# Second attention of a four-layer kernel: peaks as rows of the stacks, stacks loaded by pairs, programs written out

## Chip, cores and metric

The kernel runs on one core of a Trainium2 chip. The metric is device time in microseconds (us) from launch to end; less is better. A profiled execution records every instruction of the engines: TensorE (PE, and PEld for its weight loads), VectorE (DVE), ScalarE (ACT), GpSimd (POOL) and SyncE (SP), and the packets of the 16 DMA engines.

## The reference

Four layers work on `x` of 8 batches x 256 tokens x 128 features in f32, each with a layer norm ahead and its input added behind: an attention of 16 heads that keeps the largest 27 scores of a query, a mixture of 16 experts, a full attention with rotary positions, and a two-layer perceptron. The change is in the third, which computes, for each batch and head of 8 features:

```
q, k, v = (x @ Wq.T + bq), (x @ Wk.T + bk), (x @ Wv.T + bv)     # 16 heads of 8
q, k = rope(q), rope(k)
attn = softmax(q @ k.T / sqrt(8), axis=-1)                       # 256 x 256
out  = (attn @ v) @ Wo.T + bo
```

## The kernel before

The second attention runs 32 iterations (`ITERS`): 8 batches of 4 groups, 4 heads (`JH`) to a group. Queries and keys are f32. So that products of bf16 give f32 accuracy, each is split into three bf16 parts, and a product of two f32 vectors of 8 becomes one of 72 rows (`STACK` = 3 x 3 x 8): a *stack* of the queries holds each query part three times, a stack of the keys all three parts for each. The parts are made by ScalarE (`part`) and GpSimd (`leave`), stored to DRAM (`store_part`, six DMAs of 64 KB per batch), and read back into the stacks (`load_stack`, four DMAs per iteration: three of 24 rows x 2 KB for the queries and one of 72 rows x 2 KB for the keys). Stacks lie in `ring`, in 8 slots (`SLOTS1`) of 4 heads for queries and 8 for keys; rows 64 to 127 are cleared beforehand, so products run over 128 rows. SyncE does all of this in one queue: for each batch its stores, a wait until they have landed, then four loads. A load waits until its slot is free (`st_done` of the iteration 8 before), and until the load two before it has landed (`stack_in`).

An iteration computes, spread over several steps of each engine:
1. `scores1` (L998): the scores of 4 heads, 8 products in two halves; VectorE takes the maxima of the rows (`max_half`, L1353).
2. `split_peaks` on GpSimd splits the maxima into three bf16 parts; `turn_peaks` (L1032) turns them to 12 rows (`PEAKS` = 3 parts x 4 heads) by 256 queries in PSUM; ScalarE copies them to `pkT` (`save_pkT`, L659).
3. `turned_scores`, per head: a product of 512 columns of `sel` and `pkT` (L1010) writes minus the head's maxima, and two of 256 columns (L1013) add the turned scores; `exps` on ScalarE (L650) takes the exponential.
4. `sum_values` (L1045) multiplies by the values into one half of a bank, ScalarE saves it (`save_ot`, L715), `turn_back` (L1055) turns it back, VectorE divides (`reciprocals`, `contexts`).

`ps_o`, to which `sum_values` adds, and `ps_pkT` are the halves of one PSUM bank. In step `it` TensorE works on the scores of iteration `it`, the peaks of `it - 1`, the turned scores of `it - 2`, the values of `it - 3` and the turning back of `it - 4`. TensorE and VectorE have their first 6 iterations written out and the rest in a program loop (`Fori`), which takes slots and buffers from registers; ScalarE and GpSimd have stretches of both. ScalarE makes the parts of batches 2 to 7 beside the iterations: those of batches 2 and 3 at the end of iterations 2 to 7, of 4 and 5 in 10 to 15, of 6 and 7 in 18 to 23.

Ahead of this, each expert's weights pass through `ring`; behind it VectorE clears rows 64 to 127 of the slots again (`clear_slot`, L1558).

Of the kernel before, what the change touches and what calls it, by code (L numbers as in the profile page):

```python
# [12 lines left out]
P = 128  # L13
# [32 lines left out]
SLOTS1 = 8  # L46
PEAKS = PARTS * JH
UT = JH * KT
CANDS = KEEP - 7
# [3 lines left out]
def build(nc, x, w0, bqk0, bv0, bo0, gate, w1, w2, w5, bqk1, bv1, bo1, ffw1, ffb1, ffw2, ffb2,  # L53
          ident_d, cos_d, sin_d, triu_d, rev_d, spill_d, sel_d, out):

    with ExitStack() as ctx:
# [77 lines left out]
        pt1 = [pt_sb[:].rearrange("p a b k n -> p (a b) k n"), e_sb[:].rearrange("p a (b k) n -> p (a b) k n", k=KT)]  # L134
        sel_f = e_sb[0:PEAKS, 0, 0:2, :].rearrange("p u n -> p (u n)").rearrange("p (j n) -> p j n", j=JH)
        recip = sb("recip", [P, KT, JH])
# [74 lines left out]
        part_made, left_made, parts_out, stack_zeroed = (pair(n) for n in ("part_made", "left_made", "parts_out", "stack_zeroed"))  # L211
        stack_in = [pair("stack_in0"), pair("stack_in1")]
        stored = sem("stored")

# [25 lines left out]
        ps_o = ps[:, 6, 0:SEQ]  # L240
        ps_pkT = ps[0:PEAKS, 6, SEQ:2 * SEQ]
        ps_ctx = ps[:, 7, 0:SEQ]

# [26 lines left out]
        PARTS_AT = {1 + n: piece for n, piece in enumerate(PIECES[2 * PARTS:])}  # L270
        SETUP = 9
        ROUTE, SLOT = 8, 8
        NORMS = {"qkv0": 0, "gates": 1, "qkv1": 2, "mlp": 3}

# [6 lines left out]
        def left_of(L, b):  # L281
            return left[L][:, :, tokens(b % 2)]

        def unit_back(h, p, j, n):
# [14 lines left out]
        def _(sp):  # L299
# [8 lines left out]
            load_x(1)  # L308
            for dst, src in ((bv_b[0][:], bv0.partition_broadcast(P)), (sel_f, sel_d), (bo_b[0][:], bo0.partition_broadcast(P))):
                sp.dma_start(dst, src).then_inc(consts_in, 16)  # L310
# [9 lines left out]
            def load_stack(L, it):  # L320
# [8 lines left out]
                for a in range(PARTS):  # L329
# [5 lines left out]
                    .then_inc(stack_in[L][it % 2], 16)  # L335

            def load_batch(L, b):

                for a in range(PARTS):
                    store_part(L, b, a)  # L340
                sp.wait_ge(parts_out[L], 16 * 2 * PARTS * (b + 1))
                for g in range(GROUPS):
                    load_stack(L, b * GROUPS + g)

# [53 lines left out]
        def _(pool):  # L398
# [120 lines left out]
            def serve1():  # L519
                pool.wait_ge(q_saved[1], CHUNKS)  # L520
                pool.wait_ge(v_saved[1], TILES)
                pool.wait_ge(setup_dve, 2)

                def step(h, p):
                    if since(h, p, LAG):
                        stage_v(1, 2 * h + p - LAG)
                    split_peaks(1, h, p)

                step(0, 0)
                step(0, 1)  # L530
                for c in range(1, CHUNKS):
                    start = (c - 1) * ITERS // CHUNKS + 2
                    for n in range(2 * PARTS):
                        step((start + n) // 2, (start + n) % 2)
                        if n % PARTS < PARTS - 1:
                            leave(1, 2 * c + n // PARTS, n % PARTS)
                    for t in range(c - 1, CHUNKS if c == CHUNKS - 1 else c):
                        add_bias(2, t, bo_b[1])
                    with pool.Fori(start // 2 + PARTS, ITERS // 2 if c == CHUNKS - 1 else start // 2 + 4) as h:
# [14 lines left out]
            pool.wait_ge(setup_done, 3)  # L554
            pool.wait_ge(consts_in, 16 * 3)
            pool.wait_ge(v_saved[0], TILES)
# [36 lines left out]
        def _(act):  # L593
# [59 lines left out]
            def save_pkT(L, h, p):  # L653

                it = 2 * h + p
                act.wait_ge(peaks_T[L], it + 1)
                if since(h, p, LAG):
                    act.wait_ge(st_done[L], JH * (it - LAG + 1))
                nc.scalar.activation(pkT[0:PEAKS, p, :], ps_pkT, ACT.Copy).then_inc(pkT_saved[L], 1)  # L659

# [58 lines left out]
            def attention1():  # L719
# [10 lines left out]

                def last(it):
                    step(it // 2, it % 2)

                for it in range(2):
                    last(it)
                for c in range(1, CHUNKS):
                    start = (c - 1) * ITERS // CHUNKS + 2
                    for n in range(2 * PARTS):
                        last(start + n)
                        part(1, 2 * c + n // PARTS, n % PARTS)  # L740
                    with act.Fori(start // 2 + PARTS, ITERS // 2 if c == CHUNKS - 1 else start // 2 + 4) as h:
                        step(h, 0)
                        step(h, 1)
                for it in range(ITERS, ITERS + LAG):
                    last(it)
                save_rowsT("out1", 0)
# [83 lines left out]
        def _(pe):  # L830
# [156 lines left out]
            def scores1(h, p, hp):  # L987

                it = 2 * h + p
                if hp == 0:  # L990
                    pe.wait_ge(stack_in[1][p], 16 * 4 * (h + 1))
                if since(h, p, 1):
                    pe.wait_ge(max_done, 2 * it + hp - 1)
                dst = ps_scores(hp)
                for jj in range(2):
                    q, k = stacked(h, p, 2 * hp + jj)
                    for qt in range(KT):
                        mm = nc.tensor.matmul(dst[:, 2 * jj + qt, :], q[:, qt * P:(qt + 1) * P], k, start=True, stop=True)  # L998
                mm.then_inc(scores_done[1], 1)

            def turned_scores(L, h, p, j):

                n = JH * (2 * h + p) + j
                if j == 0:
                    pe.wait_ge(pkT_saved[L], 2 * h + p + 1)
                if j >= 2 or since(h, p, 1):
                    pe.wait_ge(pt_done[L], n - 1)
                q, k = stacked(h, p, j)
                out = ps[:, 4 + j % 2, :]
                nc.tensor.matmul(out.rearrange("p (a n) -> p a n", a=KT), sel[:, j, :],  # L1010
                                 pkT[:, p, :].unsqueeze(1).to_broadcast([P, KT, SEQ]), start=True, stop=False, skip_group_check=True)
                for kt in range(KT):
                    mm = nc.tensor.matmul(out[:, kt * SEQ:(kt + 1) * SEQ], k[:, kt * P:(kt + 1) * P], q,  # L1013
                                          start=False, stop=(L == 1 and kt == KT - 1), skip_group_check=True)
                if L == 0:
# [7 lines left out]
            def turn_peaks(L, h, p):  # L1023
# [5 lines left out]
                if since(h, p, LAG + L):  # L1029
                    pe.wait_ge(ot_saved[L], it - LAG + 1 - L)  # L1030
                for qt in range(KT):
                    mm = nc.tensor.matmul(ps_pkT[:, qt * P:(qt + 1) * P], pk[:, p, :, :, qt].rearrange("p a j -> p (a j)"), ident_b[:],  # L1032
                                          start=True, stop=True)
# [64 lines left out]
            def attention1():  # L1098
                def step(h, p):
# [9 lines left out]
                    if live(v[0]):  # L1109
                        if live(k[0]):  # L1110
                            pe.wait_ge(pkT_saved[1], 2 * k[0] + k[1] + 1)
                        sum_values(1, *v)
                    if live(t[0]):
                        turn_back(1, 2 * t[0] + t[1])

                for it in range(6):
                    step(it // 2, it % 2)
                with pe.Fori(3, ITERS // 2) as h:
                    step(h, 0)
                    step(h, 1)  # L1120
                step(ITERS // 2, 0)
                pe.wait_ge(pkT_saved[1], ITERS)
                for it in range(ITERS + 1, ITERS + LAG):
                    step(it // 2, it % 2)
# [100 lines left out]
        def _(dve):  # L1225
# [204 lines left out]

            def attention1():
                def step(h, p):
                    max_half(h, p, 0)
                    max_half(h, p, 1)
                    t = back(h, p, LAG + 2)
# [4 lines left out]
                for it in range(6):  # L1440
                    step(it // 2, it % 2)
                with dve.Fori(3, ITERS // 2) as h:
                    step(h, 0)
                    step(h, 1)
                for it in range(ITERS - LAG - 2, ITERS - 2):
# [70 lines left out]
            dve.wait_ge(weights_in, 16 * 3)  # L1516
            dve.wait_ge(consts_in, 16 * 3)
            dve.wait_ge(setup_done, 2)
# [5 lines left out]
            dve.wait_ge(setup_dve, 5)  # L1524
            nc.vector.tensor_copy(sel[0:PEAKS], sel_f).then_inc(setup_dve, 1)
            nc.vector.tensor_copy(ident_b[:], ident[:]).then_inc(setup_dve, 1)
# [138 lines left out]
```

## Time and profile before

| | |
|---|---|
| median of 3 runs | 927.92 us (925.8 to 929.47) |
| the profiled execution | 935.35 us |
| its span, first to last instruction | 933.5 us |
| mean granted TensorE clock | 0.908 of 2.4 GHz |
| busy: PE, DVE, ACT, POOL | 698.3, 706.4, 576.7, 432.6 us |
| second attention | about 693 to 879 us |

Busy shares are means over stages with different limits. Stages follow one another: the first attention to about 580 us, the experts to 650, then the second attention with its projections, and the perceptron from 879 on. In the rows below, "x" counts instructions, and `<-` names what ended an engine's idle time.

### The profile page before, as it was taken

How to read it: one execution, taken by the hardware profiler on the slowest of the kernel's cores; microseconds unless marked ns; L12 is line 12 of the kernel's file. 1: busy time of each engine (PE TensorE's matmuls, PEld its weight loads, DVE VectorE, ACT ScalarE, POOL GpSimd, SP SyncE). 2: the span in 40 equal slices, each digit the busy share in tenths (PEclk: the TensorE clock that was granted, in tenths of full speed). 3: DMA queues.
4: the chain of work that ended last, by engine and by line, in shares of the span. 5: the costliest groups of instructions: out<-in, count | busy, mean ns of one | idle time of the engine just before them, and what ended most of it. 6: DMA issues, size and time to landing. Idle time of an engine off the chain costs nothing.

```text
span 933.5 us, 17798 instructions
## 1 busy us (share of the span) xinstructions
PE 698.3 (75%) x4889; PEld 404.7 (43%) x4936; DVE 706.4 (76%) x2398; ACT 576.7 (62%) x1693; POOL 432.6 (46%) x739
## 2 busy tenths in 40 slices
PE   6567778787677776877787765297365999998877
PEld 3233434344344444444344433297133544454545
DVE  6599999999999999999999993145475555555452
ACT  5577878888687887777877872022143656565521
POOL 3255646474564764636565366240755423241130
PEclk9798988989899998899988998599597999999989
DMA  2233010010000100100010101162102222221001
GB/s 77 74 122 101 22 41 17 18 39 14 27 30 19 38 26 26 31 17 24 21 50 24 41 29 58 39 201 66 45 29 75 75 74 74 73 86 58 1 12 34
DMA packets 46952, 44.96 MB, mean 48 GB/s; under 512 B 4748, under 2 KB 34444, under 8 KB 46872
## 3 DMA queue, kind: packets, MB, share of 16 engines
q1 hardware_dynamic: 44568, 37.74, 13.0%
q0 software_dynamic: 2304, 6.29, 2.3%
q8 instruction: 33, 0.54, 0.2%
q14 instruction: 47, 0.39, 0.1%
HBM read 33.01 MB, written 11.01 MB: 47 GB/s over the span
## 4 chain that ended last, share of the span: by engine, by line
DVE 39%; PE 21%; DMA 11%; ACT 8%; issue 8%; POOL 6%; SPq 6%; POOLq 0%; DVEq 0%; ACTq 0%
DVE rest L1290 8%; DVE top L1285 6%; DMA ring<-parts_d 6%; DVE top L1271 6%; DVE top L1278 6%; DVE top L1296 5%; ACT sign L669 5%; SPq L330 4%; DMA parts_d<-hT 2%; PE ps L1045 2%; PE ps L978 2%; PE ps L1169 2%; SPq L318 2%; PE ps L926 2%; POOL xn_all L572 2%
## 5 line engine op out<-in xcount | busy, mean ns | idle before, releaser
L431 POOL TENSOR_SCALAR drop<-s_sb,thr 128x256 bf16<-128x256 f32 x256 | 230.6, 920 | 164.6 <-DVE thr L1345 164.5
L669 ACT ACTIVATE sign<-s_sb,top 128x256 bf16<-128x256 f32 x512 | 253.3, 496 | 44.8 <-DVE top L1271 43.3
L978 PE MATMUL ps<-sign,far_b 128*128 128x512 bf16 x209 | 86.2, 412 | 87.3 <-DVE top L1296 69.3
L1353 DVE TENSOR_REDUCE row_max<-ps 128x4 f32<-128x1024 f32 x64 | 78.3, 1224 | 57.6 <-PE ps L998 55.8
L979 PE MATMUL ps<-ones_b,low_b 128*128 128x512 bf16 x256 | 104.1, 407 | 17.6 <-ACT sign L669 15.5
L1010 PE MATMUL ps<-pkT,sel 128*128 128x512 bf16 x256 | 102.2, 399 | 19.3 <-ACT pt_sb L650 11.3
L1271 DVE MAX8 top<-s_sb 128x8 f32<-128x256 f32 x256 | 95.5, 417 | 19.5 <-ACT s_sb L679 19.1
L1290 DVE MATCH_REPLACE8 rest<-top,ps 128x256 f32<-128x256 f32 x256 | 105.6, 420 | 0.0
L983 PE MATMUL ps<-ring 128*128 128x256 bf16 x512 | 104.9, 289 | 0.0
L1013 PE MATMUL ps<-ring 128*128 128x256 bf16 (+1 forms) x512 | 104.0, 286 | 0.0
L1296 DVE MAX8 top<-rest 128x8 f32<-128x256 f32 x256 | 99.3, 421 | 0.0
L1285 DVE MAX8 top<-ps 128x8 f32<-128x256 f32 x256 | 96.8, 422 | 3.1 <-PE ps L983 3.0
L1278 DVE MAX8 top<-ps 128x8 f32<-128x256 f32 x256 | 95.6, 417 | 1.9 <-PE ps L983 1.9
L669 ACT ACTIVATION_READ_ACCUMULATOR sign<-s_sb,top 128x1 f32 x512 | 95.6, 187 | 0.0
L978 PEld LDWEIGHTS ps<-sign,far_b 128*128 128x128 bf16 x256 | 26.1, 102 | 135.3 <-ACT sign L669 67.5
L983 PEld LDWEIGHTS ps<-ring 128*128 128x128 bf16 x512 | 52.8, 103 | 69.6 <-issue 15.9
L679 ACT ACTIVATE s_sb<-ps 128x512 f32<-128x512 f32 x128 | 73.7, 576 | 6.7 <-PE ps L968 5.3
L659 ACT ACTIVATE pkT<-ps 12x256 bf16<-12x256 f32 x64 | 23.7, 370 | 86.8 <-PE ps L1032 86.7
L650 ACT ACTIVATE pt_sb<-ps 128x512 f32<-128x512 f32 x128 | 71.9, 587 | 4.7 <-PE ps L1013 4.4
L439 POOL COPY v_st<-v_all 128x72 f32<-128x72 f32 (+1 forms) x64 | 16.1, 251 | 126.6 <-PE ps L1045 126.6
L650 ACT ACTIVATE e_sb<-ps 128x512 f32<-128x512 f32 x128 | 71.7, 586 | 4.9 <-PE ps L1019 3.4
L1013 PEld LDWEIGHTS ps<-ring 128*128 128x128 bf16 (+1 forms) x512 | 51.4, 100 | 37.7 <-issue 9.4
(160 smaller groups left out, 1276.4 us busy)
## 6 DMA issues: line engine op xcount, KB each, us to landing
ring<-parts_d SPq DMA_DIRECT2D x192, 48.0 KB
ring<-parts_d SPq DMA_DIRECT2D x64, 144.0 KB
parts_d<-hT SPq DMA_DIRECT2D x96, 64.0 KB, 2.5
ring<-in_w SPq DMA_DIRECT2D x16, 256.0 KB, 3.0
ring<-in_w POOLq DMA_DIRECT2D x16, 256.0 KB, 3.9
dispatched<-zero_rows SPq DMA_DIRECT2D x1, 1280.0 KB, 8.3
xg<-dispatched SPq DMA_DIRECT2D x4, 320.0 KB, 5.1
expert_out<-y_sb SPq DMA_DIRECT2D x16, 80.0 KB, 2.4
```

The lines of the kernel that those rows point to most:

```text
L431: ins = nc.gpsimd.tensor_scalar(drop[:, j, qt, :], s_sb[:, p, u, :], thr[:, p, u:u + 1], None, ALU.is_lt)
L650: nc.scalar.activation(pt1[p][:, j].rearrange("p a n -> p (a n)"), ps[:, 4 + j % 2, :], ACT.Exp, scale=SCALE)\
L669: ins = nc.scalar.activation(sign[:, r, j % 2, qt, :], s_sb[:, p, u, :], ACT.Sign, scale=-1.0, bias=top[:, p, u, 8 * r + 7:8 * r + 8], acc ...
L978: nc.tensor.matmul(out, far_b[:], sign[:, r, j % 2].rearrange("p q n -> p (q n)"), start=True, stop=False, skip_group_check=True)
L979: nc.tensor.matmul(out.rearrange("p (a n) -> p a n", n=P), low_b[:], ones_b[:].unsqueeze(1).to_broadcast([P, JH, P]), start=False, stop=Fa ...
L983: mm = nc.tensor.matmul(out[:, qt * SEQ:(qt + 1) * SEQ], q[:, qt * P:(qt + 1) * P], k, start=False, stop=(qt == KT - 1), skip_group_check= ...
L1013: mm = nc.tensor.matmul(out[:, kt * SEQ:(kt + 1) * SEQ], k[:, kt * P:(kt + 1) * P], q, start=False, stop=(L == 1 and kt == KT - 1), skip_g ...
L1271: ins = nc.vector.max(top[:, p, u, 0:8], s_sb[:, p, u, :])
L1278: ins = nc.vector.max(top[:, p, KT * j + qt, 8:16], ps_rebuilt[0][:, qt * SEQ:(qt + 1) * SEQ])
L1285: nc.vector.max(top[:, p, KT * j + qt, 16:24], ps_rebuilt[1][:, qt * SEQ:(qt + 1) * SEQ]).then_inc(last_step[j], 1)
L1290: nc.vector.match_replace(rest[:, qt, :], top[:, p, KT * j + qt, 16:24], ps_rebuilt[1][:, qt * SEQ:(qt + 1) * SEQ], NEG)\
L1296: nc.vector.max(top[:, p, KT * j + qt, 24:32], rest[:, qt, :]).then_inc(last_done if qt else third_read, 1)
```

## The change

The maxima no longer go through a product with `sel`. They are written into rows 96 to 107 of the query stacks, for each of the 4 heads the same 12 rows, two heads by ScalarE and two by VectorE; rows 96 to 107 of the key stacks hold the selection (minus one in the three rows of the head, else zero), written there once, when a slot is cleared. The two products of `turned_scores` over 128 rows then subtract the maxima, and `scores1` takes rows 0 to 95 only. `sum_values` and the next `turn_peaks` now also wait for VectorE's copy (`peaks_stacked`). From iteration 2 on a load brings two iterations, with four DMAs of twice the size. All loops over iterations are written out.

```diff
+PEAK_ROWS = slice(96, 96 + PEAKS)
+SCORE_ROWS = 96
...
+        ps_peaks = ps[PEAK_ROWS, 6, SEQ:2 * SEQ]
...
+        LOADS = [(0, 1), (1, 1)] + [(it, 2) for it in range(2, ITERS, 2)]
+        LOAD_DMAS = 4
...
+        def peak_rows(it, hp):
+            row = it % SLOTS1 * JH + hp * JH // 2
+            return stack[PEAK_ROWS, row:row + JH // 2, :]
...
+            def load_groups(n):
+                it, size = LOADS[n]
+                if it + size > SLOTS1:
+                    sp.wait_ge(st_done[1], JH * (it + size - SLOTS1))
+                if n >= 2:
+                    sp.wait_ge(stack_in[1][n % 2], 16 * LOAD_DMAS * (n // 2))
+                b, g = it // GROUPS, it % GROUPS
+                row, rows = it % SLOTS1 * JH, size * JH
+                ts = slice(g * JH * SEQ, (g + size) * JH * SEQ)
+                for a in range(PARTS):
+                    sp.dma_start(stack[a * STACK // PARTS:(a + 1) * STACK // PARTS, row:row + rows, :],
+                                 parts_d[b, 0, a, :, ts].unsqueeze(0).to_broadcast([PARTS, HD, rows * SEQ])).then_inc(stack_in[1][n % 2], 16)
+                row += SLOTS1 * JH
+                sp.dma_start(stack[0:STACK, row:row + rows, :],
+                             parts_d[b, 1, :, :, ts].rearrange("a d n -> (a d) n").unsqueeze(0).to_broadcast([PARTS, PARTS * HD, rows * SEQ]))\
+                    .then_inc(stack_in[1][n % 2], 16)
...
             def save_pkT(L, h, p):
...
+                if L:
+                    nc.scalar.activation(peak_rows(it, 0), ps_peaks.unsqueeze(1).to_broadcast([PEAKS, JH // 2, SEQ]), ACT.Copy).then_inc(pkT_saved[1], 1)
...
             def scores1(h, p, hp):
...
-                        mm = nc.tensor.matmul(dst[:, 2 * jj + qt, :], q[:, qt * P:(qt + 1) * P], k, start=True, stop=True)
+                        mm = nc.tensor.matmul(dst[:, 2 * jj + qt, :], q[0:SCORE_ROWS, qt * P:(qt + 1) * P], k[0:SCORE_ROWS], start=True, stop=True)
...
             def turned_scores(L, h, p, j):
...
+                if L and j == 2:
+                    pe.wait_ge(peaks_stacked, 2 * h + p + 1)
...
-                nc.tensor.matmul(out.rearrange("p (a n) -> p a n", a=KT), sel[:, j, :],
-                                 pkT[:, p, :].unsqueeze(1).to_broadcast([P, KT, SEQ]), start=True, stop=False, skip_group_check=True)
+                if L == 0:
+                    nc.tensor.matmul(out.rearrange("p (a n) -> p a n", a=KT), sel[:, j, :],
+                                     pkT[:, p, :].unsqueeze(1).to_broadcast([P, KT, SEQ]), start=True, stop=False, skip_group_check=True)
...
             def turn_peaks(L, h, p):
...
+                if L and since(h, p, 1):
+                    pe.wait_ge(peaks_stacked, it)
...
             def attention1():
...
                         if live(k[0]):
                             pe.wait_ge(pkT_saved[1], 2 * k[0] + k[1] + 1)
+                            pe.wait_ge(peaks_stacked, 2 * k[0] + k[1] + 1)
                         sum_values(1, *v)
...
-                for it in range(6):
+                for it in range(ITERS + 1):
                     step(it // 2, it % 2)
-                with pe.Fori(3, ITERS // 2) as h:
-                    step(h, 0)
-                    step(h, 1)
...
             def attention1():
+                def stack_peaks(it):
+                    dve.wait_ge(peaks_T[1], it + 1)
+                    dve.wait_ge(pkT_saved[1], it + 1)
+                    nc.vector.tensor_copy(peak_rows(it, 1), ps_peaks.unsqueeze(1).to_broadcast([PEAKS, JH // 2, SEQ])).then_inc(peaks_stacked, 1)
+
                 def step(h, p):
                     max_half(h, p, 0)
+                    k, t = back(h, p, 1), back(h, p, LAG + 2)
+                    if live(k[0]):
+                        stack_peaks(2 * k[0] + k[1])
                     max_half(h, p, 1)
...
             def clear_slot(e):
-                for w in (w1_ring, w2_ring):
-                    nc.vector.memset(w[STACK // 32 * 32:P, e % RING], 0.0).then_inc(stack_zeroed[1], 1)
+                rows, row = slice(STACK // 32 * 32, P), (SLOTS1 + e % RING) * JH
+                nc.vector.memset(w1_ring[rows, e % RING], 0.0).then_inc(stack_zeroed[1], 1)
+                nc.vector.tensor_copy(stack[rows, row:row + JH, :].rearrange("p j (a n) -> p j a n", n=P),
+                                      sel[rows].unsqueeze(2).to_broadcast([P - rows.start, JH, SEQ // P, P])).then_inc(stack_zeroed[1], 1)
```

Beside these: `sel` is loaded and cast a second time into rows 96 to 107 at the start (one more DMA of 24 KB, one more copy), and ScalarE's and GpSimd's iterations are written out too, with the parts, the leftovers and the bias additions after the same iterations as before.

## Rows read from the trace of the kernel before

**Rows 1.** Busy time by stage: us, each engine busy (x), PEclk, DMA share, GB/s.
```profile
100.00:200.00 100.00, 77.71 (x543) 41.66 (x552) 96.88 (x363) 82.14 (x272) 54.68 (x83) 0.91 0.09 27
...
773.00:793.00 20.00, 18.30 (x154) 9.75 (x153) 10.33 (x16) 11.42 (x25) 7.63 (x23) 1.00 0.22 74
```

**Rows 2.** The chain of waits from 736 to 880 us: start, us, what.
```profile
by line: DMA ring<-parts_d 24.7%; SPq L330 13.8%; PE ps L998 9.3%; DMA parts_d<-hT 8.7%; PE ps L1045 8.7%; PE ps L1010 6.6%; SPq L318 6.3%; PE ps L1013 5.9%; issue 4.5%; PE ps L1055 2.3%; PE ps L1032 2.1%; SPq L333 1.9%; ACT ot_sb L715 0.6%
...
851.27 0.79 PE ps L998 x4
...
878.59 0.60 ACT rowsT L598
```

**Rows 3.** SyncE's queue in order of time: start us, us, line, transfer, count.
```profile
714.93 2.23 SPq L330 DMA_DIRECT2D ring<-parts_d  x3
...
778.48 2.23 SPq L330 DMA_DIRECT2D ring<-parts_d  x3
...
786.88 2.13 SPq L330 DMA_DIRECT2D ring<-parts_d  x3
...
793.74 3.77 SPq L318 DMA_DIRECT2D parts_d<-hT  x6
...
800.92 2.23 SPq L330 DMA_DIRECT2D ring<-parts_d  x3
...
842.29 2.23 SPq L330 DMA_DIRECT2D ring<-parts_d  x3
```

**Rows 4.** Two windows of 1 us in one load cycle, columns as in rows 1.
```profile
780.00:781.00 1.00, 1.00 (x10) 0.70 (x8) 0.43 (x2) 0.57 (x2) 0.76 (x5) 1.00 0.16 57
...
790.00:791.00 1.00, 0.96 (x18) 0.43 (x16) 0.81 (x1) 0.02 (x1) 0.00 (x0) 1.00 0.20 76
```

**Rows 5.** Timeline of a written-out iteration of the second attention.
```profile
727.70 0.38 PE L1010 MATMUL ps<-pkT,sel 128*128 128x512 bf16 x1
...
727.96 0.38 ACT L715 ACTIVATE ot_sb<-ps 128x256 f32<-128x256 f32 x1 [1.21 <-PE ps L1055]
...
728.13 0.38 PE L1010 MATMUL ps<-pkT,sel 128*128 128x512 bf16 x1
...
728.24 0.62 ACT L623 ACTIVATE hT<-s_sb 128x512 bf16<-128x512 f32 x1
...
729.20 1.23 DVE L1353 TENSOR_REDUCE row_max<-ps 128x4 f32<-128x1024 f32 x1 [0.84 <-PE ps L998]
...
729.71 0.36 ACT L659 ACTIVATE pkT<-ps 12x256 bf16<-12x256 f32 x1
...
730.87 1.07 PE L1045 MATMUL ps<-pt_sb,v_st 128*32 128x256 f32 x16
...
732.14 0.38 PE L1010 MATMUL ps<-pkT,sel 128*128 128x512 bf16 x1
```

**Rows 6.** Timeline of an iteration inside the program loop.
```profile
860.40 0.38 PE L1010 MATMUL ps<-pkT,sel 128*128 128x512 bf16 x1
...
865.46 0.38 PE L1010 MATMUL ps<-pkT,sel 128*128 128x512 bf16 x1
```

**Rows 7.** Groups by line and shape, whole span: count | busy us, mean ns | idle.
```profile
L650 ACT ACTIVATE e_sb<-ps 128x512 f32<-128x512 f32 x128 | 71.7, 586 | 4.9 <-PE ps L1019 3.4 <-PE ps L1013 0.7
...
L1558 DVE MEMSET ring<- 64x512 f32 x16 | 7.8, 485 | 2.0 <-issue 1.0 <-PE ps L1178 0.6
...
L1496 DVE TENSOR_TENSOR x_sb<-x_sb,ps 128x512 f32<-128x512 f32 x8 | 5.5, 682 | 4.6 <-PE ps L870 4.6
```

**Rows 8.** The page's DMA issues: count, KB each, median us to landing.
```profile
parts_d<-hT SPq DMA_DIRECT2D x96, 64.0 KB, 2.5
```

**Rows 9.** What SyncE's queue waited for, 690 to 880 us: total, times, longest.
```profile
SPq L318 <- ACT hT L623: 1.1, 2, 0.7
```

**Rows 10.** Timeline of TensorE while its granted clock was low.
```profile
712.84 0.61 PE L1010 MATMUL ps<-pkT,sel 128*128 128x512 bf16 x1
...
713.67 0.63 PE L1010 MATMUL ps<-pkT,sel 128*128 128x512 bf16 x1
```

More of the change, by code:

```diff
@@ L270, in build @@
         PARTS_AT = {1 + n: piece for n, piece in enumerate(PIECES[2 * PARTS:])}
-        SETUP = 9
+        PARTS1_AT = {(c - 1) * ITERS // CHUNKS + 2 + n: (2 * c + n // PARTS, n % PARTS) for c in range(1, CHUNKS) for n in range(2 * PARTS)}
+        BIAS_AT = {8: 0, 16: 1, 24: 2, 25: 3}
+        SETUP = 10
         ROUTE, SLOT = 8, 8
+        LOADS = [(0, 1), (1, 1)] + [(it, 2) for it in range(2, ITERS, 2)]
+        LOAD_DMAS = 4
+        LOAD_OF = {it: n for n, (it, size) in enumerate(LOADS)}
         NORMS = {"qkv0": 0, "gates": 1, "qkv1": 2, "mlp": 3}
@@ L341, in load_batch @@
                 sp.wait_ge(parts_out[L], 16 * 2 * PARTS * (b + 1))
-                for g in range(GROUPS):
-                    load_stack(L, b * GROUPS + g)
+                if L:
+                    for n in range(len(LOADS)):
+                        if LOADS[n][0] // GROUPS == b:
+                            load_groups(n)
+                else:
+                    for g in range(GROUPS):
+                        load_stack(0, b * GROUPS + g)
             sp.wait_ge(stack_zeroed[0], 2)
@@ L527, in step @@
                     split_peaks(1, h, p)
[L529 to L539, printed above, removed]
-                        step(h, 0)
-                        step(h, 1)
+                for it in range(ITERS):
+                    step(it // 2, it % 2)
+                    if it in PARTS1_AT and PARTS1_AT[it][1] < PARTS - 1:
+                        leave(1, *PARTS1_AT[it])
+                    if it in BIAS_AT:
+                        add_bias(2, BIAS_AT[it], bo_b[1])
                 for it in range(ITERS - LAG, ITERS):
@@ L729, in step @@
                         save_ot(1, 2 * v[0] + v[1])
-                def last(it):
+                for it in range(ITERS + LAG):
                     step(it // 2, it % 2)
[L734 to L745, printed above, removed]
+                    if it in PARTS1_AT:
+                        part(1, *PARTS1_AT[it])
                 save_rowsT("out1", 0)
@@ L989, in scores1 @@
                 it = 2 * h + p
-                if hp == 0:
-                    pe.wait_ge(stack_in[1][p], 16 * 4 * (h + 1))
+                if hp == 0 and it in LOAD_OF:
+                    n = LOAD_OF[it]
+                    pe.wait_ge(stack_in[1][n % 2], 16 * LOAD_DMAS * (n // 2 + 1))
                 if since(h, p, 1):
@@ L1438, in step @@
                         contexts(1, 2 * t[0] + t[1])
-                for it in range(6):
+                for it in range(ITERS):
                     step(it // 2, it % 2)
-                with dve.Fori(3, ITERS // 2) as h:
-                    step(h, 0)
-                    step(h, 1)
+                stack_peaks(ITERS - 1)
                 for it in range(ITERS - LAG - 2, ITERS - 2):
@@ L1524, in _ @@
             dve.wait_ge(setup_dve, 5)
-            nc.vector.tensor_copy(sel[0:PEAKS], sel_f).then_inc(setup_dve, 1)
+            for rows in (slice(0, PEAKS), PEAK_ROWS):
+                nc.vector.tensor_copy(sel[rows], sel_f[rows]).then_inc(setup_dve, 1)
             nc.vector.tensor_copy(ident_b[:], ident[:]).then_inc(setup_dve, 1)
```

22 lines of the change are left out of this document (11 added, 11 removed).

## The prediction, made before the change was run

> **What bounds the kernel now.** I read the windows by stage first. In the second attention (about 693 to 879 us) TensorE is busy 18.3 of 20 us at a granted clock of 1.00, and every other engine far less, so it looks like the bound [rows 1]. The chain of waits from 736 on says otherwise: the largest share, 24.7%, is DMA into `ring` (the stacks), 13.8% is SyncE issuing those loads, and with the stores of the parts (8.7% and 6.3%) SyncE's queue and its transfers hold more than half of the chain; TensorE's lines come in between [rows 2]. So two loops run side by side and almost match: the loads, and TensorE's iterations.
>
> The loop of the loads is read from SyncE's own rows. Batch 1's first load is issued at 714.93, batch 7's at 842.29: 127.36 us for six batches, 21.2 us each, 5.3 us per iteration [rows 3]. Inside one batch: first load at 778.48, the third only at 786.88, because it waits until the first has landed, the next batch's stores at 793.74, and its first load at 800.92, when those stores have landed [rows 3]. Bytes flow from 780, 1.5 us after the issue, at 57 GB/s while the queue is short, later at 76 GB/s with a DMA share of 0.20 [rows 4]. That is the share of about 3 of 16 engines, saturated: a batch is 4 x (3 x 48 + 144) KB = 1.18 MB, 15.5 us at 76 GB/s.
>
> The loop of TensorE: an iteration that is written out takes 732.14 - 727.70 = 4.44 us from its first selection product to the next one's [rows 5], an iteration inside the program loop 865.46 - 860.40 = 5.06 us [rows 6], where every address comes from registers.
>
> **The change, part by part.** *Selection products.* Four 512-column products per iteration go. Product to product with its two 256-column followers is 728.13 - 727.70 = 0.43 us [rows 5], half of it the 512 columns, so 4 x 0.215 = 0.86 us of TensorE per iteration.
>
> *Peaks as rows of the stacks.* ScalarE's copy grows from 12x256 to 12x512: a 128x512 copy of its takes 0.59 us [rows 7]. VectorE gets a copy of the same size from PSUM; the nearest row is an addition of 128x512 from PSUM, 0.68 us [rows 7]. It isn't free, since it stands in a new ring of waits: VectorE makes it between the two maxima of the iteration, after ScalarE's copy, and `sum_values` waits for it in the same iteration. Queued behind it: the second maximum on VectorE, and behind `sum_values` everything of TensorE's next iteration. Counted from an iteration's first turned product (0): ScalarE saves `ot_sb` at 727.96 - 727.70 = 0.26 for 0.38, then a part (18 of 32 iterations; it pushes the rest by about 0.5), two exponentials, and its peak copy starts at 729.71 - 727.70 = 2.0 with a part, 1.5 without [rows 5]. So it ends at 2.6 or 2.1. The first maximum starts 729.20 - 727.70 = 1.50 now, 1.07 without two selection products, and lasts 1.23: to 2.30 [rows 5]. VectorE's copy ends at 2.65 + 0.68 = 3.35 with a part, 2.35 + 0.68 = 3.05 without. With 0.07 of signalling `sum_values` and `turn_back` follow, 732.14 - 730.87 = 1.27 [rows 5]: an iteration of 4.7 us with a part, 4.4 without. The second turned products have gaps to fit in. So of the 0.86 us nearly all is given back to the new wait, and against 5.06 it is the written-out program that gains: 0.4 to 0.7 us per iteration. From below, without the new wait, it could be 4.44 - 0.86 = 3.6 us; from above, if all of the 0.68 came on top of 5.06, 5.7 us. I take 4.4 and 4.7.
>
> *Loads by pairs.* 4 DMAs of twice the size for two iterations; 68 instead of 128 issues in the stage. A batch has two loads, the third wait inside it disappears, and SyncE reaches the next batch's stores 5.9 us after its first load (eight issues; three take 2.23 us) instead of 15.3 [rows 3]. The bytes are the same. The row of 0.20 says that three engines carry them. The Trainium skill, "DMA: Bandwidth & Descriptors", section "Rules for kernel authors", says the same of the cause: a copy whose outermost dimension counts fewer than 16, such as a leading broadcast of 3, stays on that many engines; the trace's 0.20 agrees with 3/16, and by this rule a pair gets no more bandwidth than a single load. So a batch's cycle is 1.5 (issue to first bytes) + 15.5 (bytes; the 57 GB/s ramp goes, as an issue now brings twice the bytes) + 1.0 (the stores' share on these three engines, 24 KB each, behind the loads) + 0.5 (landing and next issue) = 18.5 us. In three of the six cycles something else is late next: the last part of batches 2, 4 and 6 is made by ScalarE at the end of iterations 4, 12 and 20, that is one iteration and 1.2 us after the previous batch's first iteration starts. That start is at 1.5 + 7.8 (a pair's bytes) + 0.9 = 10.2 us of the cycle; + 4.7 + 1.2 + 1.2 (two issues) + 2.5 (landing of a store [rows 8]) + 0.2 (next issue) = 20.0 us. Before, SyncE waited for a part hardly at all, 1.1 us in all [rows 9]. Six cycles: 3 x 18.5 + 3 x 20.0 = 115.5 instead of 127.4. TensorE needs 4 x 4.4 to 4 x 4.7 = 17.6 to 18.8 us per batch, just under it: the loads stay the bound, with little to spare. The bounds of this term: nothing below (the cycle stays 21.2), and 18.5 throughout.
>
> *Scores from 96 rows.* Columns and products are the same; no row shows a cost by rows. A product of 12 rows less would be nothing; I take nothing.
>
> *Programs written out.* Counted above. The first attention runs written out for 32 iterations; nothing in its windows stands out as waiting for code.
>
> *Outside the stage.* At the start one more small DMA and one 12x512 copy on VectorE; both lie beside the waits for the projections. In the mixture of experts one of two clearings per slot (0.485 us each [rows 7]) becomes a copy of 64x1024 bf16, between equal and twice that; VectorE has gaps there, and the last ones fall into the wait for the gathered rows. If that cover were gone: 8 x 0.5 = 4 us at most. I take nothing.
>
> **The sum**, against the profiled execution of 935.35 us (span 933.5; 0.8% above the median of 927.92, so I apply the difference to the median):
> - Batch 1's first load comes some 1.5 us earlier (no ramp in the third and fourth load): 713.4. Batch 7's: 713.4 + 115.5 = 828.9 instead of 842.29: -13.4 us.
> - Its first scores come 10.2 us after that instead of 851.27 - 842.29 = 9.0, as a pair must land whole [rows 2, 3]: +1.2.
> - From there to the end of the stage, 878.59 - 851.27 = 27.3 us now [rows 2]: four iterations at 4.4 instead of nearly 5, the drain as before: -2.
> - Two loops this close disturb each other, and the clock may fall now and then (below): I allow +3.
>
> Together -11.2 us: **917 us**, 1.2% faster.
>
> **The rivals.** *A: the pairs bring nothing.* The loads' cycle stays at 21.2 us, because the part or the landing sets it. For it: three saturated engines [rows 4]; by the skill's rule above it is what one expects if the ramp and the early stores are worth nothing. Against it: the bytes need only 15.5 of the 21.2 us. Then only the end of the stage gains: 2 us, 926 us.
>
> *B: TensorE's clock falls; slower than before.* Now TensorE is busy nearly throughout and has 1.00 [rows 1]. Without the selection products it idles in each iteration before `sum_values` and again for each pair. The first attention, busy 77.7 of 100 us, runs at 0.91, so 18% of it at 1.2 instead of 2.4 GHz [rows 1]. At the low level a selection product and its followers take 713.67 - 712.84 = 0.83 us [rows 10] against 0.43: everything of TensorE doubles. In the ring of waits that is the turned products and scores (0.86) and the sum with the turn (1.27): +2.1 us, an iteration of some 6.6. The Trainium skill, "TensorE: Matmul & The Clock Gate", section "HAM oscillation — how this bites in real kernels", tells of a loop that waits for DMA in each round and pays the low clock each time; by that rule the pairs' waits would cost more than their length, which this trace doesn't show yet, as the stage holds 1.00. With 14 us to lose (11.2 and the 3 allowed), 7 low iterations of 32 undo the change, 9 make it slower by 0.5%; half of them low cost 34 us: 948 us. At the first attention's 18%, 6 iterations, it would be about the same as before, 926 to 929.
>
> *C: the loads no longer bound it.* If parts come in time and the bytes flow faster in 4 KB rows than in 2 KB rows, TensorE's ring sets the pace: from iteration 2 at about 713.5, 18 x 4.7 + 8 x 4.4 = 119.8 to iteration 28, whose first scores, 0.43 later, come at 833.7 instead of 851.27 [rows 2], and 2 at the end: 19.5 us, 908 us.
>
> **How the numbers follow.** Forecast 0.56, range of its own 912 to 922; C 0.14; A 0.12; B 0.12, of which 0.04 at the mild end; a ring of waits longer than I count (5.7 us, then as slow as before or slower, 930 to 945) 0.06. About 0.5% (4.6 us) is what this kernel's measurement tells from no change, so faster means below 923.3, slower above 932.6. Faster: 0.56 + 0.14 and 0.02 of A and B: 0.72. Slower: 0.08 of B and 0.04 of the ring: 0.12. The same: 0.16. The range, 906 to 930, holds C with 2 us below it, the forecast and A with the bound of nothing gained by the pairs, and leaves out the harder half of B and of the long ring.
>
> **What would show it.** In the changed profile: 68 instead of 128 issues of loads after 690 us; batches' first loads 18.5 and 20 us apart in turn; a DMA share of 0.20 that runs on until the stores; TensorE waiting for `ring` once per batch; VectorE's copy of about 0.68 us ending just before `sum_values`, and TensorE idle there for 0.5 to 1 us; iterations of 4.4 to 4.7 us between waits. It is wrong if the share of a load is above 0.20 (more engines), if the clock of the stage is under 0.9, if iterations without a DMA wait take over 5 us, or if SyncE waits long for ScalarE's parts.

## The result and the profile after

The changed kernel takes 920.87 us (median of 8 runs, 917.9 to 923.96) where the kernel before takes 928.56 (8 runs beside them, 925.8 to 934.34): ratio 0.9919, 95% interval 0.9894 to 0.9944, that is 7.7 us less. Its profiled execution took 920.91 us, with a span of 919.1 and a mean granted clock of 0.909. The two spans differ by 14.4 us, more than the medians do, so first where that lies. Batch 0's first load, at 693.28 us before, is issued at 689.26: 4.0 us come from ahead of the stage, where the changed code is hardly met. They aren't the change's: the first experiment below, whose code up to there is that of the kernel before, issues that load at 689.77. From that load to ScalarE's first `rowsT` of the output projection the stage takes 864.56 - 689.26 = 175.3 us instead of 185.3 [rows 2]: 10.0 less. What follows differs by 0.4.

SyncE's queue after the change, where line 361 is a query part's load, 331 a part's store (start us, us, transfer, count):

```profile
689.26 2.25 SPq L361 DMA_DIRECT2D ring<-parts_d  x3
...
710.36 2.23 SPq L361 DMA_DIRECT2D ring<-parts_d  x3
...
716.26 11.68 SPq L331 DMA_DIRECT2D parts_d<-hT  x6
729.62 2.23 SPq L361 DMA_DIRECT2D ring<-parts_d  x3
...
748.74 2.23 SPq L361 DMA_DIRECT2D ring<-parts_d  x3
...
768.68 2.24 SPq L361 DMA_DIRECT2D ring<-parts_d  x3
...
774.66 6.42 SPq L331 DMA_DIRECT2D parts_d<-hT  x6
788.54 2.23 SPq L361 DMA_DIRECT2D ring<-parts_d  x3
...
826.82 2.23 SPq L361 DMA_DIRECT2D ring<-parts_d  x3
```

Batch 1's first load to batch 7's takes 116.46 us instead of 127.36 [rows 3], 19.4 a batch. The six store issues that took 3.77 us in a row now stretch over 11.68, because SyncE reaches them before the parts exist. Its waits from 690 us on say so (total, times, longest); before, the first, for stores to land, came to 18.2 us and the second, for parts, to 1.1 [rows 9]:

```profile
SPq L361 <- DMA parts_d<-hT: 33.5, 8, 7.4
SPq L331 <- ACT hT L652: 31.4, 12, 4.4
```

One window of 1 us while only a pair's bytes flow, and the same 20 us as in [rows 1] (columns as there):

```profile
784.00:785.00 1.00, 0.91 (x9) 0.57 (x6) 0.48 (x3) 0.87 (x3) 0.77 (x6) 1.00 0.18 74
...
773.00:793.00 20.00, 15.94 (x161) 9.21 (x154) 15.09 (x22) 13.22 (x27) 6.76 (x24) 1.00 0.23 81
```

A pair moves at a share of 0.18 and 74 GB/s, like a single load before [rows 4]: the rows are longer, the three engines are the same. TensorE's busy time in 20 us fell from 18.30 to 15.94 [rows 1], yet the clock is still 1.00.

An iteration, from one sum of values to the next (line 1072); 1038 is a turned product, 747 the copy of the sums, 652 a part, 689 and 1460 the two copies of the maxima, 1378 a row maximum:

```profile
735.43 0.60 PE L1038 MATMUL ps<-ring 128*128 128x256 bf16 x4
...
735.69 0.38 ACT L747 ACTIVATE ot_sb<-ps 128x256 f32<-128x256 f32 x1 [1.32 <-PE ps L1082]
735.97 0.62 ACT L652 ACTIVATE hT<-s_sb 128x512 bf16<-128x512 f32 x1
...
736.51 1.22 DVE L1378 TENSOR_REDUCE row_max<-ps 128x4 f32<-128x1024 f32 x1 [0.41 <-PE ps L1020]
...
737.59 0.59 ACT L689 ACTIVATE ring<-ps 12x512 bf16<-12x512 f32 x1
...
738.28 0.70 DVE L1460 CAST ring<-ps 12x512 bf16<-12x512 f32 x1 [0.55 <-ACT ring L689]
...
739.08 1.07 PE L1072 MATMUL ps<-pt_sb,v_st 128*32 128x256 f32 x16 [0.63 <-issue]
740.08 0.44 PE L1082 MATMUL ps<-ident,ot_sb 128*128 128x128 f32 x2
...
744.00 1.07 PE L1072 MATMUL ps<-e_sb,v_st 128*32 128x256 f32 x16 [0.62 <-issue]
...
748.41 1.07 PE L1072 MATMUL ps<-pt_sb,v_st 128*32 128x256 f32 x16 [0.63 <-issue]
```

739.08 to 744.00 holds a part: 4.92 us. 744.00 to 748.41 holds none: 4.41. VectorE, done with its maximum at 737.73, waits 0.55 us for ScalarE's copy, and the sum starts 0.1 us after VectorE's. "Issue" in front of the sum is TensorE standing there for that copy.

The chain of waits, from 736 to 870 us by line, and a piece of it in order of time (start us, us, what):

```profile
by line: issue 17.3%; PE ps L1072 15.9%; DMA ring<-parts_d 12.5%; DMA parts_d<-hT 11.3%; PE ps L1038 10.6%; PE ps L1020 6.8%; PE ps L1082 4.7%; SPq L361 3.2%; ACT e_sb L679 3.1%; ACT pt_sb L679 2.3%; ACT hT L652 2.0%; ACT ot_sb L747 1.6%; P
...
779.91 0.52 SPq L331
780.47 8.06 DMA parts_d<-hT
788.54 0.73 SPq L361
...
790.81 8.36 DMA ring<-parts_d
799.22 0.61 PE ps L1020 x4
```

SyncE and its transfers, more than half of this chain before [rows 2], are down to a good quarter. TensorE's ring of waits leads, and twice in this stretch the chain crosses over to the loads: a part, its store, 8.06 us until that has landed, a pair, 8.36 us, the scores.

### The profile page after: what moved, and what is told of

Its sections match the earlier page's. It is cut to its first block, busy times and chain, and to the rows that moved or that the text cites. A ratio compares the mean times of both kernels' runs of the same rounds, so it can differ in the third digit from the quotient of the medians.

```text
span 919.1 us, 16528 instructions
## 1 busy us (share of the span) xinstructions
PE 660.5 (72%) x4761; PEld 390.3 (42%) x4808; DVE 726.9 (79%) x2431; ACT 583.0 (63%) x1693; POOL 431.8 (47%) x739
## 4 chain that ended last, share of the span: by engine, by line
DVE 41%; PE 22%; issue 11%; ACT 11%; POOL 8%; DMA 6%; SPq 1%; DVEq 0%; ACTq 0%; POOLq 0%
DVE rest L1315 8%; DVE top L1310 7%; DVE top L1296 6%; DVE top L1303 6%; ACT sign L701 6%; DVE top L1321 5%; PE ps L1072 3%; DMA ring<-parts_d 2%; PE ps L1194 2%; PE ps L1038 2%; PE ps L1203 2%; DMA parts_d<-hT 2%; PE ps L999 2%; PE ps L947 2%; POOL xn_all L601 2%
## 5 line engine op out<-in xcount | busy, mean ns | idle before, releaser
L1004 PE MATMUL ps<-ring 128*128 128x256 bf16 x512 | 102.8, 284 | 0.0
L1038 PE MATMUL ps<-ring 128*128 128x256 bf16 x512 | 97.0, 287 | 6.0 <-ACT e_sb L679 3.5
L1004 PEld LDWEIGHTS ps<-ring 128*128 128x128 bf16 x512 | 52.2, 102 | 69.2 <-issue 15.1
L475 POOL COPY v_st<-v_all 128x72 f32<-128x72 f32 x64 | 16.1, 251 | 113.3 <-PE ps L1072 113.3
L1035 PE MATMUL ps<-pkT,sel 128*128 128x512 bf16 x128 | 51.9, 405 | 19.6 <-ACT pt_sb L679 11.7
L1044 PE MATMUL ps<-neg_b,drop 128*128 128x128 bf16 x512 | 54.2, 233 | 15.3 <-POOL drop L467 14.5
L1038 PEld LDWEIGHTS ps<-ring 128*128 128x128 bf16 x512 | 47.0, 101 | 38.6 <-issue 13.2
```

The lines of the kernel that those rows point to most:

```text
L1004: mm = nc.tensor.matmul(out[:, qt * SEQ:(qt + 1) * SEQ], q[:, qt * P:(qt + 1) * P], k, start=False, stop=(qt == KT - 1), skip_group_check= ...
```

## The experiments

Theory: two loops of nearly the same length run side by side, the loads and the ring of waits. The change shortened the loads' loop, by the pairs alone. The removed selection products are given back to the wait for VectorE's copy. Rivals: W, the gain is that the program loops went; S, it is the peaks as rows of the stacks; C, it is TensorE's clock.

All ratios are to the kernel before, run on the same chip beside them. "Cycles" is batch 1's first load to batch 7's, "stage" batch 0's first load to the point where TensorE begins to turn the result (`xn_all`) for the output projection; both from one profiled execution. From e6 on a batch's cycle is short and long in turn (in e6 14.8 and 23.6 us), as SyncE waits for late parts every second time; the six together show the pace.

| kernel | median us | ratio, 95% interval | cycles us | stage us |
|---|---|---|---|---|
| before | 928.56 | 1 | 127.36 | 184.66 |
| changed | 920.87 | 0.9919 (0.9894 to 0.9944) | 116.46 | 174.66 |
| e1 written out alone | 926.23 | 0.9982 (0.9956 to 1.0007) | 127.29 | 182.40 |
| e2 and pairs | 919.27 | 0.9903 (0.9868 to 0.9939) | 117.26 | 172.59 |
| e3 changed, single loads | 926.67 | 0.9982 (0.9958 to 1.0006) | 125.39 | 180.50 |
| e4 changed, other bank | 915.21 | 0.9873 (0.9837 to 0.9909) | 118.05 | 173.16 |
| e5 changed, part earlier | 918.10 | 0.9896 (0.9862 to 0.9931) | 116.57 | 173.04 |
| e6 changed, loads spread | 916.72 | 0.9859 (0.9825 to 0.9893) | 117.46 | 171.45 |
| e7 e5 and e6 | 910.08 | 0.9792 (0.9761 to 0.9823) | 108.28 | 164.45 |
| e8 e4, e5 and e6 | 900.11 | 0.9698 (0.9667 to 0.9728) | 102.49 | 154.47 |
| e9 e7 with selection products | 905.01 | 0.9748 (0.9711 to 0.9784) | 102.96 | 156.80 |
| e10 before, loads spread | 919.41 | 0.9900 (0.9867 to 0.9934) | 115.76 | 174.44 |

**e1: programs written out, alone.** In the kernel before, on each of four engines:

```diff
-                for it in range(6):
+                for it in range(ITERS):
                     step(it // 2, it % 2)
-                with dve.Fori(3, ITERS // 2) as h:
-                    step(h, 0)
-                    step(h, 1)
```

> The kernel before with only the second attention's programs written out on TensorE, VectorE, ScalarE and GpSimd; single loads, selection products and 128 score rows as before. Theory (the loop of the loads sets the pace, 21.2 us a batch, and the pairs shortened it): the cycle of a batch stays at 21 to 21.5 us, only the end of the stage gains, so 925 to 928 us, at most 2 us below the kernel before. Rival W (the gain of the change is that the program loops went): 920 to 922 us, and batches' first loads 19.5 us apart.

```profile
710.89 2.23 SPq L361 DMA_DIRECT2D ring<-parts_d  x3
...
838.18 2.23 SPq L361 DMA_DIRECT2D ring<-parts_d  x3
```

Cycles of 21.2 us, as before, and a time that can't be told from before's. W falls: iterations that are quicker between loads only wait longer for the next load (TensorE, from 715 to 860 us: 17.3 us instead of 8.2).

**e2: written out and by pairs.** As e1, with the changed kernel's `LOADS` and `load_groups`; selection products and 128 score rows stay.

> As the changed kernel (programs written out, loads by pairs), but with the selection products, the 12-row copy of the peaks and 128 score rows of the kernel before. Theory (the pairs bring the gain; what the removed products give is taken back by the wait for VectorE's copy): 917 to 922 us, the changed kernel's time within 3 us, cycles of 19 to 20 us. Rival S (the peaks as rows of the stacks bring the gain, by 0.86 us of TensorE per iteration): 924 to 928 us. Rival W: 920 to 922 as well, but then the run with written programs alone has it already.

The pairs alone bring e1 from 0.9982 to 0.9903, all that the full change gains. S falls. TensorE, with the products in, takes 746.77 - 742.48 = 4.29 us between loads (sums of values of two iterations):

```profile
742.48 1.07 PE L1064 MATMUL ps<-e_sb,v_st 128*32 128x256 f32 x16
...
746.77 1.07 PE L1064 MATMUL ps<-pt_sb,v_st 128*32 128x256 f32 x16
```

That is less than the changed kernel's 4.41 without them.

**e3: the changed kernel with single loads.**

```diff
-        LOADS = [(0, 1), (1, 1)] + [(it, 2) for it in range(2, ITERS, 2)]
+        LOADS = [(it, 1) for it in range(ITERS)]
```

> The changed kernel with single loads again: each iteration's four load DMAs by themselves, all else as changed. Theory: the cycle of a batch goes back to about 21 us, since the third load of a batch waits until the first has landed: 925 to 929 us. Rivals W and S (the gain is not the pairs): 919 to 923 us.

```profile
712.09 2.23 SPq L361 DMA_DIRECT2D ring<-parts_d  x3
...
837.48 2.23 SPq L361 DMA_DIRECT2D ring<-parts_d  x3
```

Cycles of 20.9 us, and the gain is gone. While single loads set the pace, the stacked peaks add nothing to e1 (both 0.9982).

**e4: the peaks in the bank of the contexts.** In the changed kernel two engines read the transposed peaks from the bank into which the sums of values are written, so the sum waits for both. In the other bank only the turning back has to:

```diff
-        ps_peaks = ps[PEAK_ROWS, 6, SEQ:2 * SEQ]
+        ps_peaks = ps[PEAK_ROWS, 7, SEQ:2 * SEQ]
...
+                if L and it >= LAG + 2:
+                    pe.wait_ge(ctx_done[1], it - LAG - 1)
...
+                        sum_values(1, *v)
+                    if live(t[0]):
                         if live(k[0]):
                             pe.wait_ge(pkT_saved[1], 2 * k[0] + k[1] + 1)
                             pe.wait_ge(peaks_stacked, 2 * k[0] + k[1] + 1)
-                        sum_values(1, *v)
-                    if live(t[0]):
                         turn_back(1, 2 * t[0] + t[1])
```

> The changed kernel with the transposed peaks in the free half of the PSUM bank of the contexts instead of that of the value sums. The value sums then wait for no copy of the peaks; only the turning back after them does. Theory (the ring scores, first maximum, ScalarE's copy, VectorE's copy, value sums, turning back sets the pace, and through late parts the loads too): the sums of an iteration (0.83 us) run beside the copies, iterations fall from 4.92 and 4.41 us to about 4.3 and 3.8, the parts come earlier, and six cycles take 111 to 113 us instead of 116.5: 914 to 917 us. Rival L (the loads alone set the pace, the ring waits for them anyway): 920 to 922 us, no change. Rival C (TensorE idles more and its clock falls): granted clock of the stage under 0.9, 922 us or more.

The time is as the theory had it, but not in the way it said. Iterations without a part fell to 4.20 us (852.34 - 848.14, two sums at the end of the stage), yet the cycles stayed, at 118.05:

```profile
836.79 0.61 PE L1020 MATMUL ps<-ring 96*128 96x256 bf16 x4 [1.84 <-DMA ring<-parts_d]
...
838.52 1.91 PE L1074 MATMUL ps<-e_sb,v_st 128*32 128x256 f32 x16
...
848.14 1.07 PE L1074 MATMUL ps<-e_sb,v_st 128*32 128x256 f32 x16
...
852.34 1.07 PE L1074 MATMUL ps<-pt_sb,v_st 128*32 128x256 f32 x16
```

TensorE now waits for a load in six places between 715 and 860 us, 13.5 us in all, where the changed kernel waits in three, 2.3 us. After five of the six the next sum takes 1.40 to 1.94 us instead of 1.07, and the granted clock is 0.91 to 0.95 in six of the seven 20-us windows from 720 to 860: part of what the ring gained went into waits and a lower clock, and the two aren't separated. A shorter ring doesn't pull the loads along: in this point rival L was right, and what was gained lies outside the cycles. The stage is 1.5 us shorter than the changed kernel's; the rest of the 0.5% isn't placed by these traces, and the two intervals overlap a little.

**e5: the part before the copy of the sums.** ScalarE waits 1.32 us in front of that copy; the part goes into this gap:

```diff
+                    if 2 * h + p in PARTS1_AT:
+                        part(1, *PARTS1_AT[2 * h + p])
                     if live(v[0]):
                         save_ot(1, 2 * v[0] + v[1])
...
-                    if it in PARTS1_AT:
-                        part(1, *PARTS1_AT[it])
```

> The changed kernel with ScalarE making a part before its copy of the value sums instead of after it: there ScalarE waits 1.3 us for TensorE, so the part should cost the ring of waits nothing. Iterations with a part fall from 4.92 to about 4.4 us and parts come 0.6 us earlier. Theory (two loops of the same length: the loads need 15.5 us of bytes and some 4 us of landing stores and issue, 19.3 us a batch, whatever TensorE does): cycles of 19.2 to 19.5 us, and 918 to 921 us, at most 3 us below the changed kernel. Rival R (late parts, and so the ring of waits, set the cycle): cycles of 18 to 18.5 us, 912 to 916 us.

```profile
767.87 1.07 PE L1072 MATMUL ps<-pt_sb,v_st 128*32 128x256 f32 x16 [0.63 <-issue]
767.97 0.63 ACT L652 ACTIVATE hT<-qk_all 128x512 bf16<-128x512 f32 x1
...
772.28 1.07 PE L1072 MATMUL ps<-e_sb,v_st 128*32 128x256 f32 x16 [0.63 <-issue]
```

An iteration with a part now takes 4.41 us, 0.5 less, and the cycles don't move: 116.57. Rival R falls; the loads need their 19.4 us by themselves.

**e6: the loads on more engines.** Another order of the stacks' rows puts the copies of a row beside each other, so that no load DMA begins with a dimension of 3:

```diff
-                for a in range(PARTS):
-                    sp.dma_start(stack[a * STACK // PARTS:(a + 1) * STACK // PARTS, row:row + rows, :],
-                                 parts_d[b, 0, a, :, ts].unsqueeze(0).to_broadcast([PARTS, HD, rows * SEQ])).then_inc(stack_in[1][n % 2], 16)
+                sp.dma_start(stack[0:STACK, row:row + rows, :],
+                             parts_d[b, 0, :, :, ts].rearrange("a d n -> (a d) n").unsqueeze(1).to_broadcast([PARTS * HD, PARTS, rows * SEQ]))\
+                    .then_inc(stack_in[1][n % 2], 16)
...
-                sp.dma_start(stack[0:STACK, row:row + rows, :],
-                             parts_d[b, 1, :, :, ts].rearrange("a d n -> (a d) n").unsqueeze(0).to_broadcast([PARTS, PARTS * HD, rows * SEQ]))\
-                    .then_inc(stack_in[1][n % 2], 16)
+                for a in range(PARTS):
+                    sp.dma_start(stack[a * STACK // PARTS:(a + 1) * STACK // PARTS, row:row + rows, :],
+                                 parts_d[b, 1, :, :, ts].rearrange("a d n -> d a n")).then_inc(stack_in[1][n % 2], 16)
```

> The changed kernel with the rows of the stacks in another order (the copies of a row next to each other), so that the outermost dimension of the load DMAs counts 24 or 8 instead of 3; same bytes, same four DMAs per load. Theory: the bytes of a pair land in 2 to 4 us instead of about 8, the stores no longer wait behind them, but the ring of waits holds the pace at 18 x 4.92 + 8 x 4.41 us between iterations 2 and 28, as long as the loads' 116 us: 917 to 921 us, no iteration waits for its loads. Rival E (the three engines are not what bounds the loads; the order changes nothing): landing of a pair still about 8 us, 920 to 922 us.

A window of 1 us in a load, and SyncE's waits for stores:

```profile
738.00:739.00 1.00, 1.00 (x17) 0.56 (x9) 0.68 (x2) 0.01 (x1) 0.39 (x2) 1.00 0.53 152
```

```profile
SPq L360 <- DMA parts_d<-hT: 11.1, 8, 1.5
```

Twice the rate, 152 GB/s instead of 74, and a share of 0.53: not three engines. The Trainium skill's rule on the outermost dimension ("DMA: Bandwidth & Descriptors", "Rules for kernel authors") is thereby borne out in both directions. SyncE waits 1.4 us for a batch's stores instead of 4.2 (33.5 / 8). Yet the cycles are as long as the changed kernel's (117.46): with the loads out of the way the ring holds the pace, at 4.93 and 4.42 us, and no product of TensorE waits for a load between 715 and 860 us. What is gained, 0.6%, a little more than forecast, lies outside the cycles; rival E falls by the rate, not by the time.

**e7: both.** e5 and e6 together.

> Both edits at once: loads on more engines, and the part before the copy of the value sums. Theory (two loops of the same length, so that only both shortened move the end): all iterations at 4.4 us, 26 x 4.41 = 115 us from iteration 2 to 28 instead of 125: 909 to 913 us. Rival E or R alone: no more than the better of the two single edits.

Against the changed kernel's 0.8% under before, e5 has 0.2 more, e6 0.6, both together 1.3; the cycles, which neither moved, fall by 8 to 9 us. That is the mark of two loops of equal length. It rests on the cycles: that 1.3 is more than 0.2 and 0.6 together is within what the intervals allow.

**e8: all three.** e4, e5 and e6 together.

> The two edits and the peaks in the bank of the contexts, so that the value sums wait for no copy. Theory: iterations at 4.2 us (as between two loads in the run with that bank alone), 26 x 4.2 = 109 us: 903 to 908 us. Rival C (a ring this short leaves TensorE idle in shorter stretches only, but the clock falls): granted clock of the stage under 0.9 and 912 us or more.

The fastest: 28 us, 3.0%, under before, and 3 us below the range that was forecast. Iterations take 4.19 us, as forecast:

```profile
744.45 1.07 PE L1074 MATMUL ps<-pt_sb,v_st 128*32 128x256 f32 x16
...
747.45 0.28 PE L1061 MATMUL ps<-ident_b,pk 128*12 128x128 bf16 x2 [0.69 <-POOL pk L500]
747.76 0.59 ACT L689 ACTIVATE ring<-ps 12x512 bf16<-12x512 f32 x1 [0.42 <-PE ps L1061]
748.46 0.70 DVE L1462 CAST ring<-ps 12x512 bf16<-12x512 f32 x1 [0.43 <-ACT ring L689]
748.64 1.07 PE L1074 MATMUL ps<-e_sb,v_st 128*32 128x256 f32 x16
```

Now GpSimd's splitting of the maxima, the turn, and the two copies one after the other are the ring; the sum no longer waits for them. Against e7 the cycles fall by 5.8 us and the stage by 10.0; what lies outside the cycles isn't placed. TensorE's clock was 1.00 in each 20-us window from 720 to 860: C falls for this run. In e1, e3, e4 and e5 three to seven of these seven windows lay below 1.00, down to 0.83 (one or two in e2, e6 and e7), and what that adds to their times isn't measured. It doesn't make their cycles: those of e1 are as long as those of the kernel before, whose windows all had 1.00.

**e9: the selection products, with the loads out of the way.** e7, but peaks and products as in the kernel before.

> Loads by pairs on more engines, part before the copy of the value sums, programs written out, but the selection products, the 12x256 copy of the peaks and 128 score rows of the kernel before. No load bounds the iteration any more, so this prices the part of the change that made the peaks rows of the stacks. Theory (the removed products are given back to the wait for VectorE's copy, and a little more): TensorE fills the iteration at 4.30 us, as between two loads in the run with written programs and pairs; 26 x 4.30 = 112 us against 115 for the same loads with stacked peaks: 905 to 909 us, 1 to 4 us under that run. Rival S (the stacked peaks gain 0.86 us per iteration once the loads are out of the way): 918 to 922 us.

The second window of [rows 1] (columns as there):

```profile
773.00:793.00 20.00, 20.00 (x191) 11.84 (x184) 13.34 (x20) 14.56 (x32) 8.75 (x28) 1.00 0.26 80
```

TensorE is busy for 20.00 of 20 us, and with 0.86 us more work per iteration it is still ahead of e7. As the change has them, the stacked peaks cost some 4 us with the loads out of the way; the intervals overlap a little, but the stage is 7.7 us longer (164.45 against 156.80), and S falls. With the other bank (e8) they may gain: the medians differ by 0.5%, but the intervals overlap and the stages, 156.80 and 154.47, are too close for one execution each.

**e10: the kernel before with the loads spread.** The edit of e6 in its `load_stack`, all else as before.

> The kernel before, with loops, single loads and selection products, and only its second attention's loads in the other row order, so that they run on 8 or more engines. Theory (loads at 21.2 us a batch and TensorE's program loop at some 5.0 us an iteration almost match): the pace falls to the program's, 4 x 5.0 = 20 us a batch, 918 to 922 us. Rival (the kernel before is bound by TensorE, busy 18.3 of 20 us, and not by the loads): 926 to 930 us.

One reordering of rows in the kernel before gives as much as the whole change (0.9900). The kernel before was bound by its loads, although TensorE was busy 18.30 of 20 us [rows 1].

## Why the prediction came out as it did

It gave 917 us, 1.2% less; 0.8% was measured, 920.87, inside the forecast's own range. In the traces, term by term:

- **Cycles: near in the sum, partly by luck.** 116.46 us against 115.5. But there were no cycles of 18.5 and 20.0 in turn; all six lay between 18.9 and 19.9. The step that failed is the cycle set by bytes, "1.5 + 15.5 + 1.0 + 0.5 = 18.5": the three without a late part took 19.1, 19.9 and 18.9 us. In the one of 19.9, from 768.68 to 788.54, bytes flow from 770 to 788, 18 us where 15.5 + 1.0 was counted, and the last store, issued by 780.47, lands only 8.06 us later, at their end. The three with a late part took 19.3, 19.9 and 19.4 instead of 20.0. There the last store was issued 17.0 to 17.6 us after the first load (counted: 17.3), and the next load followed 1.7 to 2.4 us later (counted: 2.7). So one kind was counted too short and the other too long, and the errors cancel in part. Bytes and part end nearly together there: e5, which made the parts earlier, didn't shorten the cycles, so the bytes alone ask for some 19.4 us.
- **A sign of being wrong that did appear:** "SyncE waits long for ScalarE's parts", 31.4 us. It waits there while bytes flow, which is why it cost little. And TensorE waited for `ring` not once per batch, but three times from 715 to 860 us.
- **Iteration: right in kind, 0.2 short with a part.** 4.92 against 4.7, 4.41 against 4.4. The order was as predicted: ScalarE's copy, VectorE's, sum, turn. The copy starts 2.16 us after the first turned product (735.43) instead of 2.0, and the steps from copy to copy and from copy to sum cost 0.1 each. (2.65 + 0.68 is 3.33, not 3.35, and 2.35 + 0.68 is 3.03; the iterations come out the same.) That the 0.86 us is given back, e2 shows with its 4.29 us; e9 shows a little more than that.
- **Batch 1's first load: mis-sized.** 1.5 us earlier was forecast; from batch 0's to batch 1's it is 21.10 us, 0.55 less than the 714.93 - 693.28 = 21.65 of before.
- **First scores after the last batch's load:** 837.49 - 826.82 = 10.7 us, forecast 10.2.
- **End of the stage: missed.** 864.56 - 837.49 = 27.07 us instead of 27.32; 2 were forecast. After the wait for the last pair TensorE's sum took 1.94 us instead of 1.07, at the low clock (0.52 from 840 to 842 us), and that iteration 5.93.
- **The allowance of 3 us** stands for these: the sum without it would have been -14.2, the traces give -10.0 and the medians -7.7 (interval -5.2 to -9.8). The profiled execution of before may be a little long in the stage too; that isn't settled.

A (pairs bring nothing) is refuted by e2 and e3. B: the window from 773 to 793 has 1.00, though TensorE is busy 2.4 us less in it. C came true only when the loads were spread. What the Trainium skill tells of a low clock after each wait for a DMA, weighed for B ("TensorE: Matmul & The Clock Gate", "HAM oscillation — how this bites in real kernels"), shows in the changed kernel in the iteration after the last pair's wait, not in the stage as a whole; in e4, with longer waits, it shows after five of six. The step "scores from 96 rows" holds: four products take 0.60 us over 96 rows in the changed kernel and over 128 in e2. Clearing a slot by a copy turned out cheaper than the memset it replaces:

```profile
L1589 DVE MEMSET ring<- 64x512 f32 x8 | 3.9, 485 | 2.1 <-PE ps L1203 1.1 <-issue 1.0
L1590 DVE COPY ring<-sel 64x1024 bf16<-64x1024 bf16 x8 | 2.9, 365 | 0.0
```

## What to carry to other kernels

Where two loops of equal length run side by side, an edit to either moves the end little; look for both, and judge an edit with the other loop out of the way (e7 and e9 against e5 and e2). Before making transfers fewer, look at the DMA share while they flow: 0.20 at 76 GB/s meant three engines, and another order of rows was worth as much as stacked peaks, pairs and written programs together. Work taken from the busiest engine is given back if its result comes through a longer ring; put what the ring reads where the next step needn't wait for it.

## What was not expected of the hardware

A store of 64 KB that lands in 2.5 us by the median [rows 8] takes up to 8.06 us behind a pair's load in the changed kernel; with the loads spread the median is 2.1. The perceptron's products after the stage, whose code no run changed, differ in speed between profiled executions: eight of 128x512 take 3.60 us in e2 (granted clock 1.00 from 880 to 900 us), and 6.16 and 5.18 in the changed kernel's profile (0.74). One profiled execution therefore tells nothing of 2 or 3 us in the kernel's time.
